# Graph attention in two layers: TensorE's loop starts at another point, the last rounds are ordered otherwise, and the exponential runs head by head on ScalarE with bias and row sums

## The diff under test

TensorE's first scores of the loop go ahead of it, and each slot does the scores of the slot after next at its own end: after the projection where there are q and k tiles to do, otherwise between the v products and the projection. On VectorE the subtraction and the sum of the rows are gone; the maxima are multiplied by minus the scale instead, and ScalarE takes the exponential in 16 instructions of 128x64, each with the scaled maximum as its bias and its row sum as a second output. In the last three slots VectorE writes the low part of y ahead of the transposes and handles the residuals at other places.

```diff
--- before.py
+++ after.py
@@ -175,7 +175,6 @@
 
 
         YL_CREDIT = OUT_CREDIT = Z_CREDIT = ZS_CREDIT = T_CREDIT = 2
-        SOFTMAX_STEPS = 2
         MOVES = 2 * HALVES * HALVES * LOADED
         POOL_STEPS = 3
 
@@ -495,17 +494,20 @@
             for t in range(TILES + 2, TILES + 4):
                 pe.wait_ge(v_copied, t - TILES - 1)
                 qk_tile(t, 0)
+            pe.wait_ge(masked, BOTH)
+            scores(first, BOTH)
 
             def slots(s):
                 par = 1 - (s.k // GROUP) % 2
                 tiles = NEXT_TILES[s.p // BOTH]
                 more = s.has(s.tile_pair(tiles[0]))
-                if s.has(BOTH):
-                    if s.p == GROUP - BOTH:
-                        pe.wait_ge(qk_kept, s.tiles(TILES - 1))
-                    pe.wait_ge(masked, s.count(BOTH))
-                    pe.sem_inc(passed, 1)
-                    scores(s, BOTH)
+                def later_scores():
+                    if s.has(2 * BOTH):
+                        if s.p == 0:
+                            pe.wait_ge(qk_kept, s.tiles(TILES - 1))
+                        pe.wait_ge(masked, s.count(2 * BOTH))
+                        pe.sem_inc(passed, 1)
+                        scores(s, 2 * BOTH)
 
                 if more:
                     if tiles[0] == TILES:
@@ -536,6 +538,8 @@
                         else:
                             pe.wait_ge(z_copied, s.count(plus - BOTH + 1) + ZS_CREDIT)
                         values(s, plus + BOTH)
+                if not more:
+                    later_scores()
 
                 if s.k == 0:
                     pe.wait_ge(wp_low, 2 * s.layer + 2)
@@ -546,6 +550,8 @@
                     else:
                         pe.wait_ge(z_copied, s.count(plus - BOTH + 1) + ZS_CREDIT)
                     project(s, plus)
+                if more:
+                    later_scores()
 
             run_slots(pe, slots)
 
@@ -571,7 +577,11 @@
             def exp(s, plus):
                 b = plus % 2
                 act.wait_ge(shifted, s.count(plus + 1))
-                nc.scalar.activation(e_s[b][:], e_s[b][:], ACT.Exp, scale=SCALE).then_inc(exp_done, 1)
+                for h in range(H):
+                    c = slice(h * NODES, h * NODES + NODES)
+                    last = nc.scalar.activation(e_s[b][:, c], e_s[b][:, c], ACT.Exp, scale=SCALE,
+                                                bias=row_max[b][:, h:h + 1], accum_out=row_sum[b][:, h:h + 1])
+                last.then_inc(exp_done, 1)
 
             def copy_v(s, plus):
                 b = plus % 2
@@ -672,18 +682,11 @@
             def find_max(b, count):
                 dve.wait_ge(masked, count)
                 nc.vector.reduce_max(row_max[b][:], rows_of(e_s[b]), axis=AX.X).then_inc(dve_step, 1)
-
-            def subtract_max(b, steps):
-                dve.wait_ge(dve_step, steps)
-                nc.vector.tensor_tensor(rows_of(e_s[b]), rows_of(e_s[b]),
-                                        row_max[b][:].unsqueeze(2).to_broadcast([P, H, NODES]),
-                                        ALU.subtract).then_inc(shifted, 1)
-
-            def sum_rows(b):
-                nc.vector.reduce_sum(row_sum[b][:], rows_of(e_s[b]), axis=AX.X).then_inc(dve_step, 1)
-
-            def invert_sum(b, steps):
-                dve.wait_ge(dve_step, steps)
+                dve.wait_ge(dve_step, count)
+                nc.vector.tensor_scalar(row_max[b][:], row_max[b][:], -SCALE, None, ALU.mult).then_inc(shifted, 1)
+
+            def invert_sum(b, count):
+                dve.wait_ge(exp_done, count)
                 nc.vector.reciprocal(row_inv[b][:], row_sum[b][:]).then_inc(inv_ready, 1)
 
             def transpose_p(b, mh):
@@ -701,13 +704,10 @@
                 for i in range(BOTH):
                     add_mask(i)
                     find_max(i, s.count(plus + i + 1))
-                    subtract_max(i, s.count(plus, SOFTMAX_STEPS) + i + 1)
 
             def sum_both(s, plus):
                 for i in range(BOTH):
-                    dve.wait_ge(exp_done, s.count(plus + i + 1))
-                    sum_rows(i)
-                    invert_sum(i, s.count(plus, SOFTMAX_STEPS) + BOTH + i + 1)
+                    invert_sum(i, s.count(plus + i + 1))
 
             def keep_xl(par, p, src):
                 cols = slice(p * P, (p + 1) * P)
@@ -770,18 +770,34 @@
                 dve.sem_inc(passed, 1)
                 nc.vector.bn_aggr(mean_var[b][:], stats[:]).then_inc(var_ready, 1)
 
+            def keep_yl(s):
+                dve.wait_ge(yh_kept, s.count(BOTH))
+                for i in range(BOTH):
+                    nc.vector.tensor_tensor(by_graph(y_l[i]), ps_y[:, :, i, :, :], by_graph(y_h[i]).bitcast(FP32),
+                                            ALU.subtract).then_inc(yl_kept, 1)
+
+            def residuals(s, start):
+                for plus in range(start, start + BOTH):
+                    add_residual(s, plus)
+                    moments(s, plus)
+
             def slots(s):
+                ending = not s.has(s.tile_pair(NEXT_TILES[s.p // BOTH][0]))
                 if s.has(BOTH):
                     dve.wait_ge(t_ready, s.both(1, HALVES))
                     dve.wait_ge(s_done, s.both(2))
                     shift_both(s, BOTH)
+                if ending and s.has(2 * BOTH) is False:
+                    residuals(s, -BOTH)
+                if s.has(BOTH):
                     sum_both(s, BOTH)
+                if ending:
+                    keep_yl(s)
+                if s.has(BOTH):
                     dve.wait_ge(shuffled, s.both(1, MOVES))
                     transpose_both(s, BOTH)
-                dve.wait_ge(yh_kept, s.count(BOTH))
-                for i in range(BOTH):
-                    nc.vector.tensor_tensor(by_graph(y_l[i]), ps_y[:, :, i, :, :], by_graph(y_h[i]).bitcast(FP32),
-                                            ALU.subtract).then_inc(yl_kept, 1)
+                if not ending:
+                    keep_yl(s)
                 if s.has(XA):
                     for plus in range(XA, XA + BOTH):
                         next_xl(s, plus)
@@ -790,9 +806,8 @@
                         dve.wait_ge(out_ready, s.count(b - BOTH + 1) + OUT_CREDIT)
                         dve.wait_ge(t_stored[b], s.ring(b - BOTH, 2))
                         nc.vector.transpose(z_t[b][:], z_out[b][:]).then_inc(zt_ready, 1)
-                for plus in range(BOTH):
-                    add_residual(s, plus)
-                    moments(s, plus)
+                if not ending or not s.has(BOTH):
+                    residuals(s, 0)
 
             run_slots(dve, slots, peel=1)
 
```

## The computation

```python
qkv = (x @ Wqkv + bqkv).reshape(b, n, 3, h, dh)
...
mask = adj + jnp.eye(n, dtype=adj.dtype) > 0
scale = 1.0 / jnp.sqrt(jnp.asarray(dh, dtype=x.dtype))
scores = jnp.einsum('bhnd,bhmd->bhnm', q, k) * scale
scores = jnp.where(mask[None, None], scores, jnp.finfo(scores.dtype).min)
attn = jax.nn.softmax(scores, axis=-1)
y = jnp.einsum('bhnm,bhmd->bhnd', attn, v)
...
return y @ Wproj + bproj
...
x = _layernorm(x + _L0_gnn_ref(...), axis=-1)
x = _layernorm(x + _L1_gnn_ref(...), axis=-1)
```

## Where the time went without the edit

| | |
|---|---|
| median of three runs | 1727.17 us (1721.67 to 1727.66) |
| the profiled execution | 1716.19 us, its span 1714.3 us |
| granted TensorE clock, mean | 0.993 of full speed |
| TensorE busy | 1660.8 us (97%) |
| VectorE busy | 1335.4 us (78%) |
| GpSimd busy | 873.9 us (51%) |
| ScalarE busy | 606.9 us (35%) |
| VectorE, subtraction of the maxima, L678 | 197.4 us, 1542 ns each, 128 times |
| VectorE, sums of the rows, L683 | 151.6 us, 1185 ns each, 128 times |
| VectorE, reciprocals of 16 sums, L687 | 32.4 us, 253 ns each, 128 times |
| TensorE busy in the stretch 1640 to 1680 us | 30.57 of 40 us, clock 0.91 |
| TensorE busy in the stretch 1680 to 1714 us | 17.57 of 34 us, clock 0.83 |

### One profiled run, no edit

The page is one execution under the profiler, slowest core; times in us unless marked ns, Lnnn a source line. Parts: engine busy times, 40 slices in busy tenths (PEclk is TensorE's granted clock), DMA queues, the critical chain, the costliest instruction groups (busy, mean ns, idle before and its releaser), DMA issues.

```text
span 1714.3 us, 54301 instructions
## 1 busy us (share of the span) xinstructions
PE 1660.8 (97%) x22528; PEld 1330.5 (78%) x22528; DVE 1335.4 (78%) x1608; ACT 606.9 (35%) x913; POOL 873.9 (51%) x912
## 2 busy tenths in 40 slices
PE   7999999999999999999999999999999999999985
PEld 6887887878878788888887878788787877888864
DVE  3888787777878878888888778778778777778665
ACT  5333333333433333334443333333333333333321
POOL 2445454554544555546666545445444445455455
PEclk9999999999999999999999999999999999999998
DMA  6344444434444344364554334334433433443333
GB/s 210 81 119 125 112 122 129 120 115 118 128 127 112 115 135 118 118 174 119 165 147 114 100 101 111 102 89 110 109 92 100 115 97 100 105 107 88 91 84 88
DMA packets 126576, 197.58 MB, mean 115 GB/s; under 512 B 19344, under 2 KB 60304, under 8 KB 126352
## 3 DMA queue, kind: packets, MB, share of 16 engines
q1 hardware_dynamic: 126352, 194.14, 40.8%
HBM read 76.62 MB, written 50.33 MB: 74 GB/s over the span
## 4 chain that ended last, share of the span: by engine, by line
PE 95%; DVE 2%; issue 1%; POOL 1%; DMA 0%; ACT 0%; POOLq 0%; SPq 0%; DVEq 0%
PE ps_d L421 29%; PE ps_d L423 28%; PE ps_d L422 28%; PE ps_s L442 6%; PE ps_y L460 5%; POOL e_s L805 0%; DVE row_max L674 0%; DVE e_s L678 0%; DVE e_s L667 0%; DMA w_stage<-wqkv 0%; DMA x_res<-hidden 0%; DVE xt_l L714 0%; DVE row_sum L683 0%; DVE stats L767 0%; DVE x_res L762 0%
## 5 line engine op out<-in xcount | busy, mean ns | idle before, releaser
L421 PE MATMUL ps_d<-xt_h,wqk_l 128*128 128x512 f32 x1024 | 410.5, 401 | 9.5 <-DVE xt_l L714 9.5
L423 PE MATMUL ps_d<-xt_h,wqk_h 128*128 128x512 f32 x1024 | 408.9, 399 | 0.0
L422 PE MATMUL ps_d<-xt_l,wqk_h 128*128 128x512 f32 x1024 | 404.8, 395 | 0.0
L805 POOL TENSOR_TENSOR e_s<-e_s,row_inv 128x1024 f32<-128x1024 f32 x128 | 241.2, 1906 | 133.3 <-DVE row_inv L687 133.3
L811 POOL TENSOR_TENSOR v_s<-v_s,b_v 128x512 f32<-128x512 f32 x128 | 167.4, 1309 | 235.6 <-ACT v_s L579 235.5
L850 POOL TENSOR_TENSOR x_res<-x_res,b_p 128x512 f32<-128x512 f32 x128 | 193.5, 1514 | 139.5 <-DMA x_res<-hidden 73.4
L714 DVE TENSOR_TENSOR xt_l<-x_in,xt_h 128x512 fp32r<-128x512 f32 x128 | 172.5, 1351 | 112.8 <-ACT xt_h L562 112.4
L421 PEld LDWEIGHTS ps_d<-xt_h,wqk_l 128*128 128x128 f32 x1024 | 193.0, 189 | 57.1 <-DVE xt_l L714 9.5
L422 PEld LDWEIGHTS ps_d<-xt_l,wqk_h 128*128 128x128 f32 x1024 | 193.3, 189 | 46.8
L690 DVE STREAM_TRANSPOSE t_p<-e_s 128x512 f32<-128x512 f32 x256 | 167.1, 691 | 79.3 <-POOL e_s L805 79.2
L423 PEld LDWEIGHTS ps_d<-xt_h,wqk_h 128*128 128x128 f32 x1024 | 193.3, 189 | 45.0
(11 more groups left out here) (43 smaller groups left out, 2231.6 us busy)
## 6 DMA issues: line engine op xcount, KB each, us to landing
p_t<-t_p SPq DMA_DIRECT2D x512, 128.0 KB
x_in<-x_t SPq DMA_DIRECT2D x64, 256.0 KB, 3.1
x_res<-x SPq DMA_DIRECT2D x64, 256.0 KB, 2.8
hidden<-z_s SPq DMA_DIRECT2D x64, 256.0 KB, 2.0
hidden_t<-z_t SPq DMA_DIRECT2D x64, 256.0 KB, 2.2
x_in<-hidden_t SPq DMA_DIRECT2D x256, 64.0 KB, 2.0
x_res<-hidden SPq DMA_DIRECT2D x64, 256.0 KB, 2.7
out<-z_s SPq DMA_DIRECT2D x64, 256.0 KB, 2.1
```

What stands on the lines that cost most here:

```text
L421: nc.tensor.matmul(ps, lhs_l(t), rhs_h(t), start=(t == 0), stop=False)
L422: nc.tensor.matmul(ps, lhs_h(t), rhs_l(t), start=False, stop=False)
L423: last = nc.tensor.matmul(ps, lhs_h(t), rhs_h(t), start=False, stop=(t == KT - 1))
L805: nc.gpsimd.tensor_tensor(e, e, row_inv[b][:].unsqueeze(2).to_broadcast([P, H, NODES]), ALU.mult).then_inc(normed, 1)
```

## On the chip

Run time went up by 12.7%.

The changed kernel took 1943.72 us (median of four runs, 1942.79 to 1946.72) against 1725.2 us for the kernel before. The ratio is 1.1271, 95% interval 1.1245 to 1.1298: 218.5 us slower.

The account below looks back on a forecast made before the run. The prediction took TensorE to bound the kernel. From 1727 us it took off 10 us for the end, with the loop's jump about even, giving 1717 us, range 1702 to 1815 us.

Parts of the forecast that it names:

- TensorE bounds the kernel: Whole kernel: TensorE is busy for 1660.8 of 1714.3 us and its waits are few.
- VectorE's 2.5 us per pair: Softmax: VectorE loses a subtraction (1542 ns) and a sum (1185 ns), gains some 0.25 us; worth nothing in steady slots.
- A head would take 0.33 us: ScalarE's exponentials: one head 0.33 us, perhaps 0.22 us back to back, so 3.5 us per pair in place of 1.06.
- the 3.8 us that the copy leaves: Steady slot: the first exponential has about 3.8 us before TensorE's fourth tile waits for the ps_d copy behind it.
- If the row sum costs nothing.: ScalarE's exponentials: the condition under which the first one just fits ahead of the copy that empties ps_d.
- The strongest way to the other side: Row sum adds 0.1 us per head; TensorE stalls 1.3 us twice per slot, 160 us, about 1880 us; slower 0.32.
- The waits at the loop's jump: Jump back, between scores and a q tile: ten issue waits, 16.9 us, move there; from nothing to 5 us more.
- The last three slots gain 8 to 12 us.: End: y's low part precedes the transposes, last softmax starts some 15 us sooner; 8 to 12 us credited.

## Looking back

### Why the prediction was wrong

The prediction put the time at 1717 us, with the row sum at no cost. The main cause of the measured 218.5 us is that row sum on ScalarE. It made the sixteen exponentials of a pair so slow that the copy of a q or k tile behind them came too late for TensorE, twice in each of 61 slots. With the head-by-head exponential alone the kernel took 1910.85 us, and with the same heads but the sums taken on VectorE 1739.43 us: 171.4 us are the sums', and 15.4 us over the kernel before are left for the rest of that softmax. The second cause is the jump of the turned loop: with the turned loop and the new last rounds alone it took 1756.47 us against 1724.06 us, and by the traces the ten slots with the jump, 41 us longer together, account for all of that.

- **TensorE bounds the kernel, and VectorE's 2.5 us per pair are worth nothing in the steady slots.** Right. VectorE's busy time fell from 1335.4 to 1023.3 us, and no steady slot became shorter: 25.77 us with the sums on VectorE, 28.56 us with them on ScalarE.
- **A head would take 0.33 us, 0.22 us back to back; 3.5 us per pair fit the 3.8 us that the copy leaves.** Nearly right without the sums: 0.337 us, 0.240 us apart, 3.94 us per pair, and the copy was done 0.24 us before TensorE needed it. The page "ScalarE: Activation LUTs" of the Trainium skill, section "What ACT_TABLE_LOAD costs", gives 280 ns + 0.833 ns per element for an activation with a pointer as bias, and an overlap of 93 ns between neighbours; an estimate from these figures is 333 ns for 64 elements, and 240 ns from one start to the next. The trace agrees with both (337 ns and 240 ns).
- **"If the row sum costs nothing."** This is the step that failed. The prediction named the condition and then put the likeliest time on the side where it holds, though no row showed a row sum taken inside an activation. The trace after shows 2048 instructions that read an accumulator, 192 ns each; they put 0.093 us on each head (0.333 against 0.240 us), 1.5 us on each pair. With 0.24 us to spare, 1.25 us are missing: the profile of the changed kernel shows, on average over 61 slots, waits of 77.7 / 61 = 1.27 us and 77.0 / 61 = 1.26 us.
- **The strongest way to the other side: the row sum costs something.** It was priced at 0.1 us per head, two stalls of 1.3 us per slot and 160 us in 61 slots. All three are near what the trace shows: 0.093 us, 1.27 us, and 61 slots that are 2.79 us longer, 170 us. So the mechanism was foreseen, and the prediction put its chances on the other branch. The branch's time of 1880 us was 64 us low: the turned loop added 32 us, the 10 us credited for the end did not come, the steady slots lost 10 us more than was said, and the longer exponentials elsewhere (mainly at the start, the change of layer and the end) some 17 us, 186.8 - 170. These make 69 us; the rest is rounding, 1717 + 160 being 1877, and a kernel before at 1725 us instead of 1727 us. The chance given to slower was 0.32, and the upper end of the range, 1815 us, left this branch out.
- **The waits at the loop's jump move and cost from nothing to 5 us more.** The move was right, the size wrong by eight times. With the jump behind 24 long matmuls TensorE waited 1.1 to 2.3 us in each of ten jumps; with it behind the scores, 128 small ones in 1.6 us, it waited 3.8 to 4.9 us, and behind every one of the ten a part of the next matmuls ran at the lower clock, 0.43 us from start to start instead of 0.23 us; in the kernel before the clock fell at two of the ten. Ten slots became 41 us longer. That long matmuls before the jump shorten its wait was shown by putting one projection between the scores and the jump: the ten waits fell from 43.0 us together to 18.6 us. The kernel was no faster for it, 1757.86 us against 1756.47 us, because the q tiles then started sooner and the copies behind the exponentials came too late for them. The Trainium skill, page "Runtime: NRT & Kernel Launch", section "Instruction fetch mechanics", says that a taken branch to code outside the fetched window has to wait for a fetch; the waits without a releaser right behind the jump agree with it.
- **The last three slots gain 8 to 12 us.** Wrong: from the last but one scores to the end, 0.7 us were gained without the new softmax (65.4 us against 66.1 us), and 2 us were lost with it (68.0 us; the new softmax in the old order took 72.2 us). The two steps behind it were right: the low part of y came sooner, its waits fell from 14.8 to 3.0 us, and the last scores came 13.9 us earlier, where some 15 us had been said for the last softmax. But the sum credited the earlier start of the last softmax without following it through GpSimd, where the normalisation stands behind two residual biases that wait for a reload; an inverse ready at 1717.7 us was used at 1723.79 us, and TensorE waited 9.24 us for the shuffled result. That the wait would vanish with another order on GpSimd wasn't tried.

One rival was not run by itself: that ScalarE simply has too much work. The traces speak against it. ScalarE is busy for 58% of the span after, and with 939.3 us of work instead of 606.9 us, in the kernel with heads but no sums, the steady slot was 25.77 us as before. What counts is what stands ahead of a copy.

### What to carry to other kernels

An engine that is 35% busy can still have no room at a given place: before lengthening an instruction, look up what stands behind it in the same engine's order and when the bounding engine needs that. A second output of an instruction may be a second instruction; where no trace has shown its price, the forecast is two branches, and the range has to hold both. A loop's jump costs less behind long work, but moving that work there can starve a copy and give the gain back, as it did here. An earlier start at the end of a program is worth only what every engine on the way, each in its own order, lets through.

### What the runs showed of the hardware

- A row sum from ScalarE is read out by an instruction of its own, 192 ns in the records, and makes 128x64 exponentials 0.333 us apart instead of 0.240 us. Without sums, sixteen of them took 3.94 us against 1.06 us for one of 128x1024.
- TensorE's jump back took 3.8 to 4.9 us of idle time behind small matmuls, 1.1 to 2.3 us behind 24 long ones and 1.2 to 2.5 us behind twelve. After an idle stretch of 4.88 us the granted clock was 0.60 in the next 6 us and full again in the 6 us after.
